# Two key chunks of pair 0 load ahead of two weight parts, and the weight's magnitude sums move behind the output units

## The diff under test

On SyncE the four halves of key chunks 2 and 3 of pair 0 are issued before parts 0 and 1 of the first feed-forward weight, not behind them. On VectorE the two `abs_rows` calls, which stood among the score evictions of pair 0, stand behind the softmax work of the pair, and `weight_scale` behind the three additions for the output bias. On TensorE `weight_mean` stands behind the four output units, not behind the last latent units. No operation is added or dropped.

```diff
@@ SyncE
             sp.wait_ge(sem("fold"), KC)
             sp.wait_ge(sem("accs"), 2)
+            load_keys(0, 2)
+            load_keys(0, 3)
             load_weight(w1_in, 0, 0)
             load_weight(w1_in, 1, 1)
-            load_keys(0, 2)
-            load_keys(0, 3)
             sp.wait_ge(sem("unit"), KC)
@@ TensorE
                 if i == 0:
                     lat_units(2 * KC, N_LAT)
-                    pe.wait_ge(sem("s_out"), 4)
-                    weight_mean(0, banks[1])
...
                     out_units()
+                    weight_mean(0, banks[1])
@@ VectorE
                     for u in range(1, 2 * KC, 2):
                         unit_out(u)
-                    abs_rows(2, 0)
...
-                if i == 0:
-                    abs_rows(3, 1).then_inc(sem("abs_dve"), 1)
                 score_out(i, 3)
...
                 if i == 0:
-                    weight_scale(0, banks[1])
+                    abs_rows(2, 0)
+                    abs_rows(3, 1).then_inc(sem("abs_dve"), 1)
                     dve.wait_ge(sem("cp_in"), 16)
                     dve.wait_ge(sem("cols"), 1)
                     step(vec.tensor_tensor(cp_acc, cp_t[:, 0, :], cp_t[:, 1, :], ALU.add))
                     step(vec.tensor_tensor(cp_acc, cp_acc, cp_t[:, 2, :], ALU.add))
                     vec.tensor_tensor(cp_acc, cp_acc, cp_t[:, 3, :], ALU.add).then_inc(sem("cp_acc"), 1)
+                    weight_scale(0, banks[1])
                     dve.wait_ge(sem("unit"), N_LAT)
                     ternary(0, 3, 3, 1)
                     ternary(0, 2, 2, 1)
```

## The program it belongs to

```python
x = x + xattn(layernorm(x), ctx, ctx)          # q, k, v projections, softmax over 1601 keys
x = x + attn(layernorm(x))                     # 16 heads of 32, q2l / kv2l / l2o, causal
x = x + ffn(layernorm(x))                      # 512 -> 2048 -> gelu -> 512
def bitlinear(x, W, b):
    w_scale = clip(mean(abs(W)), EPS, None)            # one number for the whole weight
    Wq = clip(round(W / w_scale), -1, 1) * w_scale     # ternary weight
    x_scale = clip(max(abs(x), axis=-1), EPS, None)
    xq = clip(round(x * (QB / x_scale)), -QB - 1, QB) * (x_scale / QB)
    return xq @ Wq.T + b
```

## The kernel as it stood

| | before |
|---|---|
| time, median of 3 runs (range) | 550.9 us (550.12 to 554.89) |
| profiled execution: time / span | 550.71 us / 548.8 us |
| TensorE (PE) busy | 529.4 us, 96% of the span |
| VectorE (DVE) busy | 347.8 us, 63% |
| ScalarE (ACT) busy | 174.5 us, 32% |
| DMA | 128.18 MB, mean 234 GB/s over the span |
| chain of waits that ended last | PE 73%, DVE 17%, DMA 7% |

### Its profile

One profiled execution on the slowest core, in us unless ns is written; L12 is line 12 of the kernel. 1 busy time (PEld: TensorE's weight loads), 2 busy tenths in 40 slices (PEclk: granted clock), 3 DMA queues, 4 the chain that ended last, 5 costly groups with the idle time before them and its releaser, 6 DMA issues.

```text
span 548.8 us, 8734 instructions
## 1 busy us (share of the span) xinstructions
PE 529.4 (96%) x3474; PEld 275.0 (50%) x3474; DVE 347.8 (63%) x712; ACT 174.5 (32%) x420; POOL 40.0 (7%) x49
## 2 busy tenths in 40 slices
PE   9999998979999999999999999999999999999986
PEld 5765353527444644536454644555453644444544
DVE  5346972995696367744795169735784269537876
ACT  0142116241145212541345114340254114521443
POOL 0000101000110011000200011001100011001010
PEclk9999999998999999999999999999999999999989
DMA  8999999799757835783676745783667560410001
GB/s 300 417 416 412 355 420 416 288 341 405 276 171 267 323 97 185 257 310 156 240 239 220 305 165 176 263 320 109 230 239 273 230 234 6 168 50 0 22 0 39
DMA packets 30761, 128.18 MB, mean 234 GB/s; under 512 B 3969, under 2 KB 4609, under 8 KB 29057
## 3 DMA queue, kind: packets, MB, share of 16 engines
q1 hardware_dynamic: 29280, 126.40, 62.0%
q10 hardware_dynamic: 1440, 1.22, 0.7%
HBM read 125.51 MB, written 2.10 MB: 233 GB/s over the span
## 4 chain that ended last, share of the span: by engine, by line
PE 73%; DVE 17%; DMA 7%; issue 1%; ACT 1%; POOL 0%; DVEq 0%; ACTq 0%; POOLq 0%
PE psum L369 24%; PE psum L413 12%; PE psum L400 12%; PE psum L364 5%; PE psum L517 4%; PE psum L573 4%; DMA b_row<-in_w 4%; DVE small L1094 3%; DMA key_ring<-in_keys 3%; PE psum L612 3%; PE psum L420 2%; DVE w_raw L1256 2%; DVE f_arena L1106 2%; PE psum L566 2%; DVE f_arena L1107 2%; DMA val_ring<-in_vals 1%
## 5 line engine op out<-in xcount | busy, mean ns | idle before, releaser
L400 PE MATMUL psum<-key_ring,qk_t 128*64 128x400 f32 (+1 forms) x512 | 92.9, 505 | 2.2 <-DMA key_ring<-in_keys 2.2
L413 PE MATMUL psum<-val_ring,p_t 128*64 128x512 f32 (+1 forms) x360 | 84.5, 599 | 3.1 <-DMA val_ring<-in_vals 3.0
L400 PEld LDWEIGHTS psum<-key_ring,qk_t 128*64 128x64 f32 x512 | 34.2, 136 | 53.2 <-issue 50.5
L369 PE MATMUL psum<-wlat_t,x1n_t 128*128 128x512 f32 x128 | 57.7, 596 | 1.8 <-ACT x1n_t L822 1.7
L413 PEld LDWEIGHTS psum<-val_ring,p_t 128*64 128x64 f32 (+1 forms) x360 | 23.6, 136 | 54.0 <-issue 43.2
L880 ACT ACTIVATE arena_a<-arena_a,small 128x64 f32<-128x64 f32 x112 | 37.2, 333 | 34.0 <-DVE small L1165 34.0
L315 POOL TENSOR_TENSOR small<-small 128x1 f32<-128x1 f32 x24 | 17.6, 733 | 410.7 <-DVE small L1024 410.7
L369 PE MATMUL psum<-w_raw,f_arena 128*128 128x512 fp8e4 x192 | 43.6, 379 | 0.0
L369 PEld LDWEIGHTS psum<-wlat_t,x1n_t 128*128 128x128 f32 x128 | 23.7, 190 | 27.3 <-issue 24.5
L822 ACT ACTIVATE x1n_t<-psum 128x512 f32<-128x512 f32 x15 | 8.9, 596 | 73.6 <-PE psum L364 73.6
L369 PEld LDWEIGHTS psum<-w_raw,f_arena 128*128 128x128 bf16 x192 | 18.3, 98 | 27.2 <-issue 7.5
(11 more groups left out here) (218 smaller groups left out, 755.1 us busy)
## 6 DMA issues: line engine op xcount, KB each, us to landing
val_ring<-in_vals SPq DMA_DIRECT2D x83, 512.0 KB, 6.0
key_ring<-in_keys SPq DMA_DIRECT2D x48, 800.0 KB, 6.9
key_ring<-in_keys SPq DMA_DIRECT2D x16, 802.0 KB, 6.4
k_bd<-in_vals SPq DMA_DIRECT2D x13, 512.0 KB, 6.3
f_arena<-in_w SPq DMA_DIRECT2D x4, 1024.0 KB, 16.8
val_ring<-in_vals SPq DMA_DIRECT2D x7, 320.0 KB, 3.5
f_arena<-in_fold SPq DMA_DIRECT2D x4, 512.0 KB, 5.4
x_in<-in_x SPq DMA_DIRECT2D x8, 256.0 KB, 2.7
```

Of the source, the lines that this page charges most:

```text
L369: mm = nc.tensor.matmul(bank, lhs(n), rhs(n), start=(n == 0), stop=(n == k - 1))
L400: mm = nc.tensor.matmul(bank[b * T:(b + 1) * T, 0:KEYS[c]], qk_t[:, 2 * h + kk, b * T:(b + 1) * T], key_unit(c, h)[:, kk, b, :], start=(h ...
L413: mm = nc.tensor.matmul(banks[0][b * T:(b + 1) * T, :], p_t[0:r, t, b * T:(b + 1) * T], val_slots[n % VSLOTS][0:r, b, :], start=(t == 0), ...
```

## On the chip

The edit cost 1.1% of the run time.

The changed kernel takes 557.72 us, the median of 4 runs (555.27 to 559.52), against 551.63 us for the kernel before (4 runs, 550.12 to 554.89). The ratio is 1.0108 with a 95% interval of 1.0071 to 1.0145: slower by about 1.1%, or 6 us. The profiled execution took 555.27 us with a span of 553.3 us, 4.5 us over the span before (548.8); it is the fastest of the four.

What follows compares the result with a forecast made beforehand. The prediction took the first 75 us to have a full DMA queue and a TensorE hardly ever idle. It summed 550.9 + 5.5 - 1 = 555.4, plus 0.4 for the clock: 555.8 us, range 552.3 to 558.8.

Steps and rivals of the forecast that it cites:

- The gain near zero: Pair 0 on TensorE: 2.2 us of key waits go, but come back as a longer wait for the last value tiles.
- the wait that was named: TensorE's wait for pair 0's last value tiles at 67.44 us, 0.40 us before, claimed to take back the 2.2 us.
- The slip of VectorE's first ternary call: VectorE's first ternary call moves from 56.77 us to between 61.0 and 63.3 us, 4.3 to 6.5 us later.
- the start of the output units: TensorE's output units, ahead of the mean, run from 58.90 to 62.60 us, or up to 2.2 us earlier.
- Nothing is caught up: VectorE, 9.78 us busy of 11 after the first ternary call, passes on the slip, about 5.5 us, to TensorE.
- the 0.79 us that I took for TensorE's wait at 71.14 us: TensorE's turn of the attention output at 71.14 us was said to wait 0.79 us for VectorE already.
- 1 us given back at the latent product: The latent product's 1.7 us wait for a copy behind a weight load shrinks as the load is in time: 1 us back.
- The rival: Strongest way to no slowdown: later VectorE gaps and DMA waits of pair 1 absorb the slip, leaving about 551 us.
- The 0.4 us counted for a lower clock: Added to the whole time, 0.4 us for a possible lower clock after the idle time.
- the 4.9 of the forecast: Whole kernel: the forecast loss, 5.5 us of slip less 1 us given back, plus 0.4 us for the clock.
- the 4.5 that was summed: Whole kernel: 5.5 us of slip less 1 us given back, without the 0.4 us for the clock.

## Afterwards

### Why the time came out as forecast, and where the terms were off

**The cause.** The change made the kernel slower, by 6.1 us in the medians (557.72 against 551.63 us), because it put the matmul that adds up the weight's magnitudes behind pair 0's output units on TensorE. VectorE, which needs that mean before it can make any ternary weight, stood idle for 5.04 us, and its first ternary call slipped by 6.85 us. Putting only that matmul ahead of the sixth value tile, with all else as changed, took the kernel from 1.0108 to 1.0029 of the time before (551.8 us). Moving only the mean and its thresholds, in the kernel before, cost 1.0128 (558.28 us). Exchanging only the loads gave 1.0011 (551.44 us), with an interval that holds 1.

**"The gain near zero" was right, the place was not.** The forecast was that TensorE's 2.2 us of waits for pair 0's keys would go and come back as a wait for the last value tiles, since the same bytes stand ahead of those. The waits for keys did go, and the output units still started 0.16 us later than before (59.06 against 58.90 us). But the wait that was named, at the last tiles, grew only from 0.40 to 0.57 us. Most of the time was given back earlier, at the value tiles ahead of the output units: there the kernel before had no wait in its trace and the changed one has five, 1.68 us together, the longest 0.79 us.

**The slip of VectorE's first ternary call was forecast at 4.3 to 6.5 us, and 5.5 was used; it measured 6.85 us.** The term that was too small is the start of the output units. I had allowed them up to 2.2 us earlier, and by the step above they could not start earlier; with 58.90 us kept, the sum gives 6.5. The other 0.3 us are the 0.16 us by which the units came later and 0.16 us more than counted from their end to the first ternary call (0.86 us, where 0.7 was counted).

**"Nothing is caught up" was right for VectorE.** Three ternary calls and the normalisation of the next pair stand ahead of the scaling of the attention output in VectorE's program, and all moved with the first: TensorE's turn of that output went from 71.14 to 77.99 us, the same 6.85 us. TensorE met the slip first at a place that the forecast did not name, the turn of the next pair's normalised rows (3.66 us of waiting), and then at that output (1.35 us). One reading behind the step was wrong: the 0.79 us that I took for TensorE's wait at 71.14 us was idle time of the weight loads alone. The matmuls had no wait there before; their last one ended at 71.17 us, and VectorE had the output ready at 71.08 us:

```profile
70.15 1.02 PE L599 MATMUL psum<-x1n_t,x_even 128*128 128x512 f32 x2
...
70.34 0.74 DVE L1379 TENSOR_SCALAR scores<-psum,small 128x512 f32<-128x512 f32 x1
```

With no more than 0.1 us between the two the slip passed on nearly whole all the same. The Trainium skill (TensorE: Matmul & The Clock Gate, "Architectural detail: the array is 16× 32×32, not 1× 128×128") says that VectorE's queue is strictly first in, first out. The trace agrees: through the 5.04 us nothing behind the waiting reduction started. The next pair's normalisation does not depend on the mean, and its rows had landed by about 60.0 us (issued at 42.6 us, 17.4 us to landing); it began at 70.80 us, behind the ternary calls.

**"1 us given back at the latent product" was right.** That product, the first of pair 0's self-attention in the turn of pair 1, waits for a copy on ScalarE which stands behind the sums of two weight parts, and the forecast was that the parts would have landed in time. The timelines, before and then after:

```profile
81.17 1.06 ACT L851 ACTIVATE x_odd<-w_raw 128x1024 bf16<-128x1024 f32 x1 [8.75 <-DMA w_raw<-in_w]
```

```profile
91.81 0.60 ACT L821 ACTIVATE x1n_t<-psum 128x512 f32<-128x512 f32 x1 [5.27 <-PE psum L364]
```

Before, the four sums began at 81.17 us, when the part had landed, and the copy followed them at 85.97 us without a gap; afterwards they began at 81.67 us and were done 5.27 us before the copy could start. The product's wait fell from 1.67 to 0.69 us. That is 0.98 us, and the slip went from 6.85 to 5.87 us. The rival, in which later gaps of VectorE and DMA waits take up the slip, failed: 5.87 us still stood at 129 us.

**The 0.4 us counted for a lower clock stand on no row, and the runs show anything from nothing to more than 2 us.** Granted clock by stretch (length, five engines, clock, DMA share, GB/s) of the changed kernel:

```profile
70.00:74.00 4.00, 0.34 (x3) 0.19 (x2) 3.19 (x6) 0.00 (x0) 1.45 (x2) 0.92 1.03 423
74.00:76.00 2.00, 2.00 (x6) 1.06 (x5) 1.97 (x2) 0.60 (x1) 0.00 (x0) 0.50 1.00 410
...
78.00:84.00 6.00, 6.00 (x41) 5.01 (x42) 4.77 (x4) 2.84 (x5) 0.00 (x0) 1.00 1.01 418
```

and of the kernel before:

```profile
124.00:126.00 2.00, 2.00 (x11) 2.00 (x10) 0.56 (x1) 0.60 (x1) 0.00 (x0) 0.50 1.02 418
```

In the changed kernel the clock falls to half, the 1.2 GHz level, towards the end of the 3.66 us in which TensorE waited for VectorE; what ran slowly then ran while VectorE was the limit, so it cost nothing. In the kernel before it falls in front of pair 2's query, on TensorE's own path, at a wait of 2.07 us behind shorter ones for value tiles, and the 1.07 us of eight transposes become 1.94. At the same place the changed kernel waited 2.34 us and kept a clock of 1.00. The start of pair 2's first scores, before and then after:

```profile
138.22 2.92 PE L400 MATMUL psum<-key_ring,qk_t 128*64 128x401 f32 x16
```

```profile
142.48 2.92 PE L400 MATMUL psum<-key_ring,qk_t 128*64 128x401 f32 x16
```

From those transposes to these scores the changed kernel's profiled execution is 1.61 us quicker (129.33 to 142.48 us, against 123.46 to 138.22), which is why its span is only 4.5 us longer. That the two profiled executions differ by 4.6 us (555.27 against 550.71), close to the 4.9 of the forecast, is luck: the slip that was left was 5.87 us, not the 4.5 that was summed, and the kernel before lost 1.61 us at another place, where its clock fell. The other three runs of the changed kernel have spans of 554.5 to 557.7 us at mean clocks of 0.982 to 0.988, against 0.994 in the profiled one, so the 6.1 us of the medians contain some clock; where in those runs it was lost no trace shows. Five of the 19 runs of the kernel before had the same mean clock of 0.994, with spans of 548.4 to 550.3 us against 553.3 us: at equal mean clock 3.0 to 4.9 us of the loss remain. The Trainium skill (same page, "HAM oscillation — how this bites in real kernels") says that TensorE's clock falls again when it has waited long enough between bursts; the trace agrees with the direction, with the 0.50 behind the 3.66 us gap.

**What is left.** With the whole change, but the mean ahead of the sixth value tile, the kernel was still about 1.2 us over before (ratio 1.0029). VectorE does its 4.46 us of magnitude sums there in its full stretch and gains 1.77 us from the earlier scores (copies at 51.39 against 53.16 us); the difference, 2.69 us, is close to the 2.61 us by which the first ternary call slipped. That share was not isolated by a run of its own. In the changed kernel the same sums seem to cost nothing more, as they fall into time in which VectorE would have waited for the mean: with the sums left where they were it stood idle for 6.60 us, with them there for 5.04 us.

### What to carry to other kernels

When a small result that another engine waits for is moved behind a long block, price it by what stands behind the waiting instruction in that engine's program: here the place of a matmul of some 0.3 us cost about 6 us, because an idle VectorE took a full one's place. With a DMA share of 1.0, as here, ask what the last bytes feed before counting a wait as a gain: the new order of the loads took away 2.2 us of waits for keys and added 1.9 us of waits for values. Give the moved instruction the earliest place at which its inputs are there, not the end of the block.

### What the runs showed of the hardware

The same half clock cost nothing or over two microseconds, by where it fell. In the kernel before with only the mean put behind the output units, VectorE had the scaled attention output ready 0.55 us sooner than in the changed kernel (its scaling began at 76.64 against 77.19 us), and yet the latent product came 1.69 us later (94.15 against 92.46): TensorE's clock was still down when the next pair's query began. The query and the granted clock of that kernel:

```profile
78.35 5.55 PE L369 MATMUL psum<-xn_t,wqk_fold 128*128 128x128 f32 x32
```

```profile
78.00:84.00 6.00, 6.00 (x36) 5.94 (x35) 2.99 (x3) 2.75 (x5) 0.00 (x0) 0.65 1.01 419
```

and the query of the changed kernel:

```profile
78.49 3.74 PE L369 MATMUL psum<-xn_t,wqk_fold 128*128 128x128 f32 x32
```

The changed kernel had a clock of 1.00 from 78 to 84 us. The difference is 2.24 us from the clock alone in this stage (0.55 + 1.69); the rows agree, with 1.81 us more for the query and 0.46 us more for the four transposes ahead of it (1.12 against 0.66 us).
